# Grouped-query projections: two rotary products on VectorE, adds on GpSimd, query norm factors moved into the exponential

**Profiler page.** The page is one execution under the profiler, slowest core; times in us unless marked ns, Lnnn a source line. Parts: engine busy times, 40 slices in busy tenths (PEclk is TensorE's granted clock), DMA queues, the critical chain, the costliest instruction groups (busy, mean ns, idle before and its releaser), DMA issues. The chain is left out here.

```text
span 1296.8 us, 16339 instructions
## 1 busy us (share of the span) xinstructions
PE 1129.0 (87%) x4986; PEld 604.1 (47%) x4986; DVE 809.0 (62%) x1215; ACT 561.3 (43%) x1501; POOL 342.2 (26%) x348
## 2 busy tenths in 40 slices
PE   0289997899968999999978997987997879979998
PEld 0045553455534444444436773446853348644443
DVE  7799995999956676667664443696504974224222
ACT  4355664556542232323232454675724757410110
POOL 0336654266550000000010000575502755200000
PEclk9989999899987999999987999898998979979999
DMA  7000000000033000000130001200000000000000
GB/s 282 24 1 1 1 1 1 1 0 1 21 147 141 1 1 0 1 0 0 36 162 1 2 2 43 113 1 1 2 1 1 0 0 0 0 9 1 1 0 32
DMA packets 5491, 33.38 MB, mean 26 GB/s; under 512 B 528, under 2 KB 1936, under 8 KB 3536
## 3 DMA queue, kind: packets, MB, share of 16 engines
q1 hardware_dynamic: 5424, 32.61, 6.5%
HBM read 31.56 MB, written 1.05 MB: 25 GB/s over the span
## 5 line engine op out<-in xcount | busy, mean ns | idle before, releaser
L815 POOL TENSOR_TENSOR decays<-decays,scores 128x768 f32<-128x768 f32 x64 | 119.8, 1874 | 135.3 <-ACT decays L750 135.1
L1103 PE MATMUL ph<-h,weights 128*128 x256 | 116.9, 601 | 0.0
L583 PE MATMUL pg<-h,weights 128*128 (+1 forms) x136 | 67.0, 616 | 55.8 <-PEq L361 54.3
L2149 POOL TENSOR_TENSOR spare<-m,weights 128x256 f32<-128x256 f32 x80 | 91.1, 1158 | 91.5 <-DVE m L2170 90.5
L750 ACT ACTIVATE decays<-pcum,neg_cum 128x256 f32<-128x256 f32 (+1 forms) x256 | 86.2, 425 | 7.1 <-PE pcum L636 6.8
L883 DVE SCALAR_TENSOR_TENSOR conv<-px,pp,conv 128x510 f32<-128x510 f32 (+2 forms) x102 | 75.9, 744 | 16.0 <-ACT conv L722 13.6
L583 PE MATMUL px<-h,weights 128*128 x136 | 72.5, 658 | 13.0 <-DVE conv L883 13.0
L1160 ACT ACTIVATE up<-ph 128x512 f32<-128x512 f32 x44 | 26.3, 597 | 129.6 <-PE ph L1103 129.6
L1103 PEld LDWEIGHTS ph<-h,weights 128*128 128x128 f32 x256 | 49.4, 193 | 62.2 <-issue 62.2
L1407 POOL TENSOR_TENSOR prob_gqa<-prob_gqa,inverse_gqa 128x128 f32<-128x128 f32 (+1 forms) x128 | 62.0, 506 | 59.4 <-DVE inverse_gqa L1397 57.8
L1767 POOL MEMSET halves<- 64x64 f32 x4 | 0.6, 145 | 279.4 <-POOLq L1011 279.2
(11 more groups left out here) (350 smaller groups left out, 2588.1 us busy)
## 6 DMA issues: line engine op xcount, KB each, us to landing
weights<-in_w_mixer SPq DMA_DIRECT2D x2, 2048.0 KB, 18.6
weights<-in_w_moe SPq DMA_DIRECT2D x2, 1536.0 KB, 8.3
moe_rest<-in_w_moe SPq DMA_DIRECT2D x2, 1536.0 KB, 13.5
weights<-in_w_gqa SPq DMA_DIRECT2D x1, 3072.0 KB, 10.3
weights<-in_w_gqa SPq DMA_DIRECT2D x1, 2048.0 KB, 14.8
weights<-in_w_moe SPq DMA_DIRECT2D x1, 1920.0 KB, 8.7
weights<-in_w_mixer SPq DMA_DIRECT2D x1, 1536.0 KB, 12.4
weights<-in_w_moe SPq DMA_DIRECT2D x1, 1152.0 KB, 12.6
```

The costliest lines, as they stand in the source:

```text
L583: op = nc.tensor.matmul(out[0:m, :], w[:, col + k * m:col + (k + 1) * m], net.h[:, ds(i * PAIR + k * TOK, TOK)], start=(k == 0), stop=(k = ...
L815: nc.gpsimd.tensor_tensor(decays[:, head % 4], decays[:, head % 4], scores[:], ALU.mult).then_inc(decay_scaled, 1)
L1103: op = nc.tensor.matmul(out[:], wt[:, n * D + k * P:n * D + (k + 1) * P], net.h[:, ds(i * PAIR + k * TOK, TOK)], start=(k == 0), stop=(k = ...
L2149: op = nc.gpsimd.tensor_tensor(out[:, :, s, :], src[:, :, 1 - s, :], sin[:, None, s, :].to_broadcast([P, 4, HALF]), ALU.mult)
```

**Old kernel.**

- time, median of 3: 1300.31 us (1295.31 to 1301.39)
- the profiled execution: its own time, its span: 1298.61 us, 1296.8 us
- TensorE, VectorE, ScalarE, GpSimd busy: 87%, 62%, 43%, 26% of the span
- projections of the grouped-query stage (line 1968): first and last matmul: 814.6 us, 1045.6 us
- last score product of the first unit (line 1345), first pair: 888.6 us
- same line, last unit of the second pair: 1113.6 us
- scale of four norm factors on VectorE (line 2167), 700 to 1000 us, mean: 569 ns
- reciprocal of 128x2 on VectorE (line 1397), same stretch, mean: 160 ns
- Square of one head, 128x128, on ScalarE (line 2046), and the read of its sum, same stretch, means: 367 ns, 204 ns
- TensorE idle ahead of line 1968, put down to VectorE's line 2170, whole span: 29.2 us, in 46 waits

**Computes.**

```python
h = rmsnorm(hidden, attn_norm_w)
q = (h @ q_w.T).reshape(B, S, Hq, hd)
k = (h @ k_w.T).reshape(B, S, Hkv, hd)
v = (h @ v_w.T).reshape(B, S, Hkv, hd)
q = rmsnorm(q, q_norm_w).transpose(0, 2, 1, 3)
k = rmsnorm(k, k_norm_w).transpose(0, 2, 1, 3)
...
q = apply_rope(q, cos, sin)     # [x1*c - x2*s, x2*c + x1*s] on the two halves of a head
k = apply_rope(k, cos, sin)
...
scores = jnp.einsum('bhqd,bhkd->bhqk', q, k) * scale
scores = jnp.where(causal[None, None], scores, jnp.finfo(scores.dtype).min)
attn = jnp.einsum('bhqk,bhkd->bhqd', jax.nn.softmax(scores, axis=-1), v)
hidden = hidden + attn @ o_w.T
```

**Patch.** VectorE reads a chunk from PSUM twice, without its norm factor, and multiplies it by the cosines and, with the halves of each head swapped, by the sines. GpSimd adds both products into one of four buffers. ScalarE squares a chunk in one instruction, and VectorE sums the squares by heads. The factors are made once for each tile of tokens. Those of the keys are multiplied into the keys by VectorE ahead of their turning. Those of the queries enter in the attention: VectorE multiplies the negated maximum by them (a 128x2 product in each unit, which waits for the maximum), and the exponential takes them as its scale. A chunk is turned four steps after its projection.

```diff
-    LAG, ROTATED = 5, 3
+    LAG, ROTATED = 4, 4
...
     def maximum(self, i, u, link, factor):
-        nc.vector.tensor_reduce(self.neg_max[:, u % DEPTH, :], scores, AX_X, ALU.max,
-                                negate=True).then_inc(self.max_ready, 1)
+        link(nc.vector.tensor_reduce(self.neg_max[:, u % DEPTH, :], scores, AX_X, ALU.max,
+                                     negate=True))
+        nc.vector.tensor_tensor(self.shift[:, u % DEPTH, :], self.neg_max[:, u % DEPTH, :],
+                                factor, ALU.mult).then_inc(self.max_ready, 1)
...
-                                      bias=self.neg_max[:, slot, t:t + 1],
+                                      bias=self.shift[:, slot, t:t + 1],
+                                      scale=factor[:, t:t + 1],
...
-                pe.wait_ge(rotated_ready, i * QK + j + 1)
+                if c < QK_CHUNKS - 1:
+                    pe.wait_ge(rotated_ready, i * QK + j + 1)
+                else:
+                    pe.wait_ge(key_scaled, i * TILES + j // QK_CHUNKS + 1)
...
-                for head in range(4):
-                    cols = slice(head * Q_HEAD, (head + 1) * Q_HEAD)
-                    op = nc.scalar.activation(chunk_sq[:, j % 2, head], src[:, cols], ACT.Square,
-                                              scale=scale[:, n:n + 1],
-                                              accum_out=head_scale[:, j % 4, head:head + 1])
+                act.wait_ge(chunk_summed, i * QK + max(j - 1, 0))
+                nc.scalar.activation(chunk_sq[:, j % 2].rearrange("p h d -> p (h d)"), src,
+                                     ACT.Square, scale=scale[:, n:n + 1]) \
+                    .then_inc(chunk_squared, 1)
...
+            def head_factors(i, step):
+                n, c, j = chunk_of(step)
+                if c != QK_CHUNKS - 1:
                     return
+                f = factor[:, n]
                 act.wait_ge(chunk_summed, i * QK + j + 1)
+                nc.scalar.activation(f, square_sum[:, n], ACT.Ln, scale=1.0 / Q_HEAD, bias=eps) \
+                    .then_inc(factor_log, 1)
+                act.wait_ge(factor_log, i * TILES + n + 1)
+                nc.scalar.activation(f, f, ACT.Exp, scale=-0.5, bias=scale_ln[:, 1, n:n + 1]) \
+                    .then_inc(factor_ready, 1)
...
                     pool.wait_ge(qk_taken, i * QK + j + 1)
-                    for s in range(2):
-                        op = nc.gpsimd.tensor_tensor(
-                            out[:, :, s, :], src[:, :, 1 - s, :],
-                            sin[:, None, s, :].to_broadcast([P, 4, HALF]), ALU.mult)
-                    op.then_inc(sin_ready, 1)
+                    pool.wait_ge(qk_turned, i * QK + max(j - ROTATED + 1, 0))
+                    nc.gpsimd.tensor_tensor(rotated[j % ROTATED], by_cos[:, j % 2],
+                                            by_sin[:, j % 2], ALU.add).then_inc(rotated_ready, 1)
...
+            def rotate(i, step):
+                dve.wait_ge(chunk_squared, i * QK + j + 1)
                 dve.wait_ge(rotated_ready, i * QK + max(j - 1, 0))
+                v.tensor_tensor(by_cos[:, j % 2].rearrange("p (h s d) -> p h s d", **shape),
+                                src, cos, ALU.mult)
+                v.tensor_tensor(by_sin[:, j % 2].rearrange("p (h s d) -> p h s d", **shape),
+                                src[:, :, ::-1], sin, ALU.mult).then_inc(qk_taken, 1)
+
+            def sum_squares(i, step):
+                v.tensor_reduce(square_sum[:, n, 4 * c:4 * c + 4], chunk_sq[:, j % 2], AX_X,
+                                ALU.add).then_inc(chunk_summed, 1)
+
+            def scale_key(i, step):
+                dve.wait_ge(rotated_ready, i * QK + j + 1)
+                dve.wait_ge(factor_ready, i * TILES + n + 1)
+                key = rotated[j % ROTATED].rearrange("p (h d) -> p h d", h=4)
+                v.tensor_tensor(key, key, factor[:, n, Q_HEADS:, None].to_broadcast(
+                    [P, KV_HEADS, Q_HEAD]), ALU.mult).then_inc(key_scaled, 1)
```

More of the change, by code:

```diff
@@ L1319, in __init__ @@
         self.neg_max = sb("neg_max", [P, DEPTH, ST])
+        self.shift = sb("shift", [P, DEPTH, ST])
         self.total = sb("total", [P, DEPTH, ST])
@@ L1382, in mixed_up_to, with maximum @@
         return self.mixed, (i * self.banks + bank) * (self.per_bank - 1) + place + 1
-    def maximum(self, i, u):
+    def maximum(self, i, u, link, factor):
         nc = self.net.nc
@@ L1410, in normalise, with exponential @@
         op.then_inc(self.prob_ready, 1)
-    def exponential(self, i, u):
+    def exponential(self, i, u, factor):
         nc, slot = self.net.nc, u % DEPTH
@@ L1884, in stage_gqa @@
     QK = TILES * QK_CHUNKS
-    LAG, ROTATED = 5, 3
-    LINKS = QK + 2
+    LAG, ROTATED = 4, 4
+    HEADS_OF_TILE = Q_HEADS + KV_HEADS
+    LINKS = U + 2
     net.next_stage()
@@ L1901, in stage_gqa @@
         spare = net.m[:].rearrange("p (n d) -> p n d", d=CHUNK)
-        normed, by_cos = spare[:, 0:2], spare[:, 2:4]
+        by_cos = spare[:, 0:2]
         by_sin = net.f_pair[:, 0:2 * CHUNK].rearrange("p (n d) -> p n d", n=2)
-        rotated = sb("rotated", [P, ROTATED, CHUNK])
+        more = sb("rotated", [P, ROTATED - 2, CHUNK])
+        rotated = [spare[:, 2], spare[:, 3], *(more[:, n] for n in range(ROTATED - 2))]
         h_norm = sb("h_norm", [P, PAIR])
@@ L1912, in stage_gqa @@
         scale = sb("scale_gqa", [P, TILES])
-        head_scale = sb("head_scale", [P, 4, 4])
+        scale_ln = sb("scale_ln", [P, 2, TILES])
+        square_sum = sb("square_sum_gqa", [P, TILES, HEADS_OF_TILE])
+        factor = sb("factor", [P, TILES, HEADS_OF_TILE])
         def rows_of(place):
@@ L1926, in stage_gqa @@
         chunk_ready, qk_taken, v_taken = sem("chunk_ready"), sem("qk_taken"), sem("v_taken_gqa")
[L1927 to L1930, removed]
+        chunk_squared, chunk_summed = sem("chunk_squared"), sem("chunk_summed")
+        factor_log, factor_ready = sem("factor_log"), sem("factor_ready")
+        rotated_ready, key_scaled = sem("rotated_ready"), sem("key_scaled")
         qk_turned, qk_stored = sem("qk_turned"), sem("qk_stored")
@@ L1941, in chunk_of, with factor_of @@
             return n, c, n * QK_CHUNKS + c
+        def factor_of(u):
+            b, head = divmod(u, Q_HEADS)
+            return factor[:, b * ST:(b + 1) * ST, head]
         block = mem.enter_context(nc.Block())
@@ L1980, in turn_chunk @@
                     op = nc.tensor.transpose(att.pt[j % 2][:, hd * P:(hd + 1) * P],
-                                             rotated[:, j % ROTATED, hd * P:(hd + 1) * P],
+                                             rotated[j % ROTATED][:, hd * P:(hd + 1) * P],
                                              net.ident[:])
@@ L2041, in square_chunk @@
                     return
-                act.wait_ge(qk_taken, i * QK + max(j - 3, 0))
-                for head in range(4):
-                    cols = slice(head * Q_HEAD, (head + 1) * Q_HEAD)
-                    op = nc.scalar.activation(chunk_sq[:, j % 2, head], src[:, cols], ACT.Square,
-                                              scale=scale[:, n:n + 1],
-                                              accum_out=head_scale[:, j % 4, head:head + 1])
[L2049 to L2054, removed]
+                act.wait_ge(chunk_summed, i * QK + max(j - 1, 0))
[5 more added lines that the diff above has]
+                if c != QK_CHUNKS - 1:
                     return
-                s = head_scale[:, j % 4]
+                f = factor[:, n]
                 act.wait_ge(chunk_summed, i * QK + j + 1)
[L2058 to L2061, removed]
+                nc.scalar.activation(f, square_sum[:, n], ACT.Ln, scale=1.0 / Q_HEAD, bias=eps) \
[3 more added lines that the diff above has]
+                    .then_inc(factor_ready, 1)
             def store_chunk(i, step):
@@ L2081, in _ @@
                 act.wait_ge(norm_summed, i + 1)
-                nc.scalar.activation(scale[:], att.po[1][:, 0:TILES], ACT.Ln, scale=1.0 / D,
+                nc.scalar.activation(scale_ln[:, 0], att.po[1][:, 0:TILES], ACT.Ln, scale=1.0 / D,
                                      bias=eps).then_inc(scale_log, 1)
                 act.wait_ge(scale_log, i + 1)
-                nc.scalar.activation(scale[:], scale[:], ACT.Exp, scale=-0.5) \
+                nc.scalar.activation(scale_ln[:, 1], scale_ln[:, 0], ACT.Copy, scale=-0.5)
+                nc.scalar.activation(scale[:], scale_ln[:, 0], ACT.Exp, scale=-0.5) \
                     .then_inc(scale_ready, 1)
@@ L2091, in _ @@
                     if 0 <= step - 1 < STEPS:
-                        scale_heads(i, step - 1)
+                        head_factors(i, step - 1)
                     if step >= LAG + 1:
@@ L2097, in _ @@
                     if u < U:
-                        att.exponential(i, u)
+                        att.exponential(i, u, factor_of(u))
```

(41 more changed lines are left out.)

**Outcome.** Change in run time: -2.4%.

The changed kernel takes 1266.88 us (median of 4 runs, 1266.77 to 1267.88) against 1297.81 us beside it on the same chip; the ratio is 0.976, 95% interval 0.973 to 0.979. The profiled executions span 1265.1 us after and 1296.8 us before, 31.7 us apart.

A forecast was written before the change was run, and what follows sets the result against it. VectorE was taken to bound the projections, TensorE nearly level after the change. Projections at 59 instead of 74 us a pair save 30 us, attention costs 1.5 a pair, leaving 27: 1273 us, 1263 to 1288 in 8 of 10 cases.

The forecast's parts named there:

- VectorE set the pace, at 3.1 us a step: Projections before the change: VectorE busy 18.34 of 20 us, TensorE waiting for it; a pair takes 74 us, 3.1 a step.
- the 0.57 us of the product that scales a chunk's four norm factors: Projections before the change: VectorE's time for the factors of one chunk, counted as 0.57 us.
- The 3.07 us summed up for a chunk: VectorE's work on a chunk before: factors 0.57 us, two products of 0.69 and an add of 1.12.
- the way to 1304 us: Projections after: GpSimd's add holds VectorE's sum of squares, a chunk again costs 3.2 us, total 1304; no separate chance given.
- VectorE would need 12.8 us a tile and TensorE as much: Projections after: VectorE about 2.15 us a chunk plus key product and 1.3 us wait; TensorE 0.49 turning, 1.75 projecting a step.
- 59 us a pair with filling and draining: Projections after: four tiles at 13.3 us make 53, plus 6 to fill and drain, instead of 74; saves 15 a pair.
- the attention pays 1.5 us a pair: Attention after: small product lengthens scores to exponential by 0.3 to 0.7 us a unit, mostly hidden by lag; 1.5 a pair lost.
- 30 less 3: Whole kernel: 30 us saved in two pairs' projections, less 1.5 us a pair in the attention, leaving 27 us gained.

**Why the prediction was right, and where its steps missed.**

The kernel became faster by 30.9 us where 27 were forecast. Before, a chunk of the projections took VectorE 3.20 us, its waits for GpSimd included. Now it takes three passes 0.60 us apart, less than TensorE's step of 2.16 us, and TensorE sets the pace. What shows it is a pair of kernels in which the add of the two rotary products was put back on VectorE. With that alone, and GpSimd idle, the kernel took 1282.3 us instead of 1266.9; with GpSimd also adding into an unread tile, and so holding VectorE's add, it took 1309.1, above the 1299.4 of the kernel before in the same runs.

So two things make the gain: the add is off VectorE, and none of the three passes left to it is held by GpSimd. The two products read the chunk from PSUM and only their table from SBUF, and where the first of them began while GpSimd's add ran, in 32 of 40 chunks, it still took 0.68 to 0.69 us. The third pass, the sum of squares, has two possible reasons, which no run separates. It reads only one SBUF tile, but it also began ahead of GpSimd's add in all 40 chunks, and in the kernel before a product that reads two SBUF tiles and began 0.04 us ahead of GpSimd's took its usual 0.69 us too.

- **That VectorE set the pace, at 3.1 us a step: right, with parts missed.** Behind the last projection, where the backlog drains, VectorE took 3.20 us a chunk. The prediction saw the add held by GpSimd (1.21 instead of 0.69 us there) but took the 0.57 us of the product that scales a chunk's four norm factors as its own cost. It is 0.22 us where GpSimd rests and 0.69 beside it. About 1.0 us of the 3.20 was hold, and the period was a loop of GpSimd's two products (2.36 us) and VectorE's norming product. The 3.07 us summed up for a chunk was about right all the same, since the measured durations had the hold in them. That it met the 3.1 us a step was chance: those were 74 us over 24 steps, with filling and draining in them, while VectorE has 20 chunks, and the steady pace was 15.7 us a tile of six steps, 2.6 us a step. The Trainium skill, in "SBUF — State Buffer", section "Who interferes with whom", says that a VectorE instruction with two SBUF inputs contends with a GpSimd instruction that reads SBUF, that a `tensor_scalar` can do so in the modes that use both ports, and that a `tensor_reduce` on trn2 never does. The traces agree on the first two: beside GpSimd's work the VectorE add took 1.40 us and the factor product 0.69. On the third no run here can tell, as the sum of squares always began first.
- **That the sum of squares could be held too (the way to 1304 us): it wasn't.** It took 0.68 us in each of the 40 chunks. The 3.2 us a chunk of that way also don't follow from its terms, two passes of 0.69 and one of 1.12 us, which are 2.5.
- **That VectorE would need 12.8 us a tile and TensorE as much, so 13.3 together, 59 us a pair with filling and draining: right in kind, mis-sized.** TensorE took 2.16 us in a step with a turning and 1.72 in one without, 12.5 us a tile without a gap, since three VectorE passes at 0.60 us leave slack. (The forecast's own terms for TensorE, five turnings of 0.49 and six projections of 1.75 us, are 12.95 and not 12.8.) Counted as the forecast counted, up to the last score product of the first unit, the first pair went from 74.04 to 56.16 us, 17.9 less where 15 were forecast; up to the first score product 17.2 and 16.4 us were saved in the two pairs. With the squares put back on ScalarE head by head, and VectorE down to two passes, the time stayed at 1266.9 us: TensorE is the limit now. With each chunk turned five steps after its projection again it stayed at 1266.7 us. Of the 17.2 us of the first pair 7.4 came from the drain: VectorE had been four chunks behind when TensorE finished projecting.
- **That the attention pays 1.5 us a pair, as the lag of four units hides the rest: too little.** Without the query factors there the kernel took 1262.0 us, so they cost 4.9 us in all where I had 3. Between the first and the last scores they cost 1.8 us in each pair (53.7 us with them, 51.8 without). What I had left out is the exponentials, 0.10 us longer each with a scale from memory; I had counted only the product behind the maximum. With the scale operand alone taken out the kernel took 1264.3 us, too close to both to split the cost by the time, but the scores took 52.2 us in each pair, so that most of the 1.8 us there goes with the operand. The Trainium skill, in "ScalarE: Activation LUTs", section "What ACT_TABLE_LOAD costs", says that each per-partition pointer operand adds about 93 ns to an ACTIVATE. The trace nearly agrees, with 102 ns (387 to 489 and 486 to 588 ns).
- **TensorE's clock: missing from the sum.** Before, TensorE waited 2.1 to 2.5 us ahead of three of the last four turnings of a pair, and the granted clock was 0.50 from 880 to 890 us, so that the first units of attention ran at 1.2 GHz (scores every 1.6 us instead of 0.8), two units in the first pair and three and a part in the second. After the change it was 1.00 there. Set against the kernel without the query factors, whose attention has the same instructions as before, the attention before took 2.6 us more from the first to the last scores of pair 2 (54.4 and 51.8), and 1.5 us more in pair 1 (53.3 and 51.8). So by the traces the clock gave back about 4 us, which nearly paid for the factors. No run changed the clock alone.

The trace's sum: 33.6 us from the projections and about 4 us from the clock, less about 5 us for the factors and 0.9 us at the start, are 31.7 us. The forecast was 30 less 3. The projections gave 3.6 us more than forecast and the clock 4 that the forecast lacked, and the factors took 2 more. That the forecast lies so near is in part luck: apart from the clock its misses nearly cancel (27.7 us would be left), and the 4 us of the clock are what it fell short by.

**What to carry to other kernels.**

Before counting an instruction's mean as its cost, look at what runs beside it: a VectorE instruction of 128x4 elements that takes 0.69 us next to GpSimd and 0.22 alone is waiting, not working. When work is split between VectorE and GpSimd, give VectorE the passes that read PSUM and at most one SBUF tile, and GpSimd the one that reads two, look at which of two neighbours begins first, and compare VectorE's time per step with TensorE's. A stage whose consumer lags pays in its pace, in the backlog at its end, and once more if TensorE's clock falls while it waits.

**What the hardware showed that I had not expected.**

- A hold showed only where GpSimd had begun first: in the kernel before, VectorE's cosine product from two SBUF tiles, 0.04 us ahead of GpSimd's, took 0.69 us, and its add, which began inside GpSimd's product, took 1.21 us.
- VectorE's 128x512 passes took 0.68 us each but followed each other every 0.60 us where no wait lay between them (845.55, 846.15, 846.74), and 0.72 us apart where one did (881.31 and 882.03 in the kernel before).
- Reading PSUM with the halves of each head swapped cost nothing: 0.681 us, against 0.690 for the product in order.
- GpSimd's add of 128x512 took 1.27 us, and its product of only 128x256 with swapped halves and a broadcast table 1.15 us. No run here tells why.
- TensorE's granted clock fell in the middle of a stage where it waited for VectorE: 0.77 over 830 to 845 us with VectorE's add held, where it waited 5.23 us, and 0.50 over 880 to 890 us in the kernel before, where it waited 2.1 to 2.5 us ahead of turnings of 0.66 to 1.12 us.
